# The text feed-forward as one stream with operands split in two parts

## What was changed

Every operand of the two products is split into a high part (a copy rounded to F32R) and a low part (the operand minus its high part). Each f32 product becomes three single F32R passes into the same PSUM bank: high weight with high data, high with low, low with high. ScalarE writes the high parts; VectorE writes the low parts of `x`, of `w1` and of the hidden tiles, and GpSimd those of `w2`. The loops over batches are unrolled into one stream of 32 units (batch, hidden tile): the up products run two units ahead of the down products, across batches. There are four PSUM banks for hidden tiles, three SBUF buffers, and two sets of output banks.

```diff
--- before.py
+++ after.py
@@ -3400,63 +3400,145 @@
 
 
 def relu_ffn(g, x, out, w1, w2, b1, b2, NF):
-
     nc = g.nc
+    TH = 3
+    units = [(b, f) for b in range(NB) for f in range(NF)]
+    HALF = NF // 2
     with ExitStack() as ctx:
         sc = Scope(nc, ctx, "tf")
-        hid = sc.sb("hid", [P, 2, S_TXT])
-        ps_h = [sc.ps(f"ps_h{j}", [P, 512]) for j in range(2)]
-        ps_y = sc.ps("ps_y", [P, KD, 512])
-        h_ready = sc.sem("h_ready")
-        hid_done = sc.sem("hid_done")
-        y_ready = sc.sem("y_ready")
-        y_used = sc.sem("y_used")
+        xs = [sc.sb(f"x{n}", [P, KD, 2, S_TXT], F32R) for n in range(2)]
+        w1s = [sc.sb(f"w1{n}", [P, KD, NF * P], F32R) for n in range(2)]
+        w2s = [sc.sb(f"w2{n}", [P, NF, D], F32R) for n in range(2)]
+        hid = sc.sb("hid", [P, TH, S_TXT])
+        hs = [sc.sb(f"h{n}", [P, TH, S_TXT], F32R) for n in range(2)]
+        ps_h = sc.ps("ps_h", [P, 4, 512])
+        ps_y = sc.ps("ps_y", [P, 2, KD, 512])
+        x_high = sc.sem("x_high")
+        x_low = sc.sem("x_low")
+        w1_high = sc.sem("w1_high")
+        w1_low = sc.sem("w1_low")
+        w2_high = sc.sem("w2_high")
+        w2_low = sc.sem("w2_low")
+        h_filled = sc.sem("h_filled")
+        h_taken = sc.sem("h_taken")
+        h_high = sc.sem("h_high")
+        h_low = sc.sem("h_low")
+        h_used = sc.sem("h_used")
+        y_taken = sc.sem("y_taken")
         block = ctx.enter_context(nc.Block())
 
-        def at(t, k, b):
-            return t[:, k, bass.ds(b * S_TXT, S_TXT)]
+        def of_batch(t, b):
+            return t[:, :, b * S_TXT:(b + 1) * S_TXT]
+
+        def w1_half(t, n):
+            return t[:, :, n * HALF * P:(n + 1) * HALF * P]
+
+        def w2_half(t, n):
+            return t[:, n * HALF:(n + 1) * HALF, :]
+
+        PASSES = ((0, 0), (0, 1), (1, 0))
 
         @block.tensor
         def _(pe):
-            def up(b, f):
-                pe.wait_ge(hid_done, b * NF + (f + 1))
+            mm_ = nc.tensor.matmul
+
+            def up(u):
+                b, f = units[u]
+                if f == 0:
+                    pe.wait_ge(x_low, b + 1)
+                if b == 0 and f % HALF == 0:
+                    pe.wait_ge(w1_low, f // HALF + 1)
+                if u >= 4:
+                    pe.wait_ge(h_taken, u - 3)
                 for k in range(KD):
-                    mm = nc.tensor.matmul(ps_h[f % 2][:], w1[:, k, f * P:(f + 1) * P], at(x, k, b),
-                                          start=(k == 0), stop=(k == KD - 1))
-                mm.then_inc(h_ready, 1)
-
-            with nc.tensor.Fori(0, NB) as b:
-                up(b, 0)
-                for f in range(NF):
-                    if f + 1 < NF:
-                        up(b, f + 1)
-                    if f == 0:
-                        pe.wait_ge(y_used, b + 1)
-                    pe.wait_ge(hid_done, b * NF + (f + 3))
-                    for m in range(KD):
-                        mm = nc.tensor.matmul(ps_y[:, m, :], w2[:, f, m * P:(m + 1) * P], hid[:, f % 2, :],
-                                              start=(f == 0), stop=(f == NF - 1))
-                mm.then_inc(y_ready, 1)
+                    for n, (a, c) in enumerate(PASSES):
+                        mm = mm_(ps_h[:, u % 4, :], w1s[a][:, k, f * P:(f + 1) * P], xs[c][:, k, b % 2, :],
+                                 start=(k == 0 and n == 0), stop=(k == KD - 1 and n == 2))
+                mm.then_inc(h_filled, 1)
+
+            def down(u):
+                b, f = units[u]
+                pe.wait_ge(h_low, u + 1)
+                if b == 0 and f % HALF == 0:
+                    pe.wait_ge(w2_low, f // HALF + 1)
+                if f == 0 and b >= 2:
+                    pe.wait_ge(y_taken, b - 1)
+                for m in range(KD):
+                    for n, (a, c) in enumerate(PASSES):
+                        mm = mm_(ps_y[:, b % 2, m, :], w2s[a][:, f, m * P:(m + 1) * P], hs[c][:, u % TH, :],
+                                 start=(f == 0 and n == 0), stop=(f == NF - 1 and n == 2))
+                mm.then_inc(h_used, 1)
+
+            up(0)
+            up(1)
+            for u in range(len(units)):
+                if u + 2 < len(units):
+                    up(u + 2)
+                down(u)
 
         @block.scalar
         def _(act):
-            nc.scalar.copy(hid[:, 0, 0:1], g.ident[:, 0:1]).then_inc(hid_done, 2)
-            with nc.scalar.Fori(0, NB) as b:
-                for f in range(NF):
-                    act.wait_ge(h_ready, b * NF + (f + 1))
-                    nc.scalar.activation(hid[:, f % 2, :], ps_h[f % 2][:], ACT.Relu,
-                                         bias=b1[:, f:f + 1]).then_inc(hid_done, 1)
+            ac = nc.scalar
+
+            def split_x(b):
+                if b >= 2:
+                    act.wait_ge(h_filled, (b - 1) * NF)
+                ac.copy(xs[0][:, :, b % 2, :], of_batch(x, b)).then_inc(x_high, 1)
+
+            split_x(0)
+            for n in range(2):
+                ac.copy(w1_half(w1s[0], n), w1_half(w1, n)).then_inc(w1_high, 1)
+            for n in range(2):
+                ac.copy(w2_half(w2s[0], n), w2_half(w2, n)).then_inc(w2_high, 1)
+            for u, (b, f) in enumerate(units):
+                act.wait_ge(h_filled, u + 1)
+                if u >= TH:
+                    act.wait_ge(h_low, u - TH + 1)
+                ac.activation(hid[:, u % TH, :], ps_h[:, u % 4, :], ACT.Relu, bias=b1[:, f:f + 1]).then_inc(h_taken, 1)
+                act.wait_ge(h_taken, u + 1)
+                if u >= TH:
+                    act.wait_ge(h_used, u - TH + 1)
+                ac.copy(hs[0][:, u % TH, :], hid[:, u % TH, :]).then_inc(h_high, 1)
+                if f == 1 and b + 1 < NB:
+                    split_x(b + 1)
+
+        @block.gpsimd
+        def _(pool):
+            for n in range(2):
+                pool.wait_ge(w2_high, n + 1)
+                nc.gpsimd.tensor_tensor(w2_half(w2s[1], n), w2_half(w2, n), w2_half(w2s[0], n).bitcast(F32),
+                                        ALU.subtract).then_inc(w2_low, 1)
 
         @block.vector
         def _(dve):
-            nc.vector.memset(out[:, 0, 0:1], 0.0).then_inc(y_used, 1)
-            dve.wait_ge(y_used, 1)
-            with nc.vector.Fori(0, NB) as b:
-                dve.wait_ge(y_ready, b + 1)
+            ve = nc.vector
+
+            def split_x(b):
+                dve.wait_ge(x_high, b + 1)
+                ve.tensor_tensor(xs[1][:, :, b % 2, :], of_batch(x, b), xs[0][:, :, b % 2, :].bitcast(F32),
+                                 ALU.subtract).then_inc(x_low, 1)
+
+            def take(b):
+                dve.wait_ge(h_used, (b + 1) * NF)
                 for m in range(KD):
-                    last = nc.vector.scalar_tensor_tensor(at(out, m, b), ps_y[:, m, :], b2[:, m:m + 1], at(x, m, b),
-                                                          ALU.add, ALU.add)
-                last.then_inc(y_used, 1)
+                    last = ve.scalar_tensor_tensor(of_batch(out, b)[:, m], ps_y[:, b % 2, m, :], b2[:, m:m + 1],
+                                                   of_batch(x, b)[:, m], ALU.add, ALU.add)
+                last.then_inc(y_taken, 1)
+
+            split_x(0)
+            for n in range(2):
+                dve.wait_ge(w1_high, n + 1)
+                ve.tensor_tensor(w1_half(w1s[1], n), w1_half(w1, n), w1_half(w1s[0], n).bitcast(F32),
+                                 ALU.subtract).then_inc(w1_low, 1)
+            for u, (b, f) in enumerate(units):
+                dve.wait_ge(h_high, u + 1)
+                ve.tensor_tensor(hs[1][:, u % TH, :], hid[:, u % TH, :], hs[0][:, u % TH, :].bitcast(F32),
+                                 ALU.subtract).then_inc(h_low, 1)
+                if f == 2 and b + 1 < NB:
+                    split_x(b + 1)
+                if f == 2 and b > 0:
+                    take(b - 1)
+            take(NB - 1)
 
 
 class AttentionTiles:
```

## What the kernel has to compute

```python
B, S, D, DFF = 4, 512, 256, 1024
h = layer_norm(x + attn_out, g1, beta1)
ff = jax.nn.relu(h @ w1.T + b1) @ w2.T + b2
return layer_norm(h + ff, g2, beta2)
```

## The kernel as it stood

| | us |
|---|---|
| median of 3 runs | 2802.45 (2800.17 to 2806.13) |
| the profiled execution: its own time | 2800.31 |
| the profiled execution: its span | 2798.5 |
| TensorE busy in the span | 2334.9 (83%) |
| VectorE / ScalarE / GpSimd busy | 1268.4 / 824.7 / 665.2 |

### Profiler output for the unedited kernel

One profiled execution on the slowest core, in us unless ns is written; L12 is line 12 of the kernel. 1 busy time (PEld: TensorE's weight loads), 2 busy tenths in 40 slices (PEclk: granted clock), 3 DMA queues, 4 the chain that ended last, 5 costly groups with the idle time before them and its releaser, 6 DMA issues. The chain is left out here.

```text
span 2798.5 us, 33454 instructions
## 1 busy us (share of the span) xinstructions
PE 2334.9 (83%) x12418; PEld 1578.3 (56%) x12418; DVE 1268.4 (45%) x2278; ACT 824.7 (29%) x1614; POOL 665.2 (24%) x809
## 2 busy tenths in 40 slices
PE   4999889777776778599978966899988897699995
PEld 3444334445554556499866744555544675466664
DVE  4777620365553466476343233444423553422222
ACT  1555512132231322443133422322314222122221
POOL 4011020333332334532102742000011100122222
PEclk7999989878888688699978977999978997699998
DMA  3000000020000312100030240000000004411113
GB/s 80 1 1 1 1 30 0 15 14 1 1 1 1 89 36 58 50 1 1 1 119 18 95 112 16 1 1 1 1 11 25 1 1 144 163 33 33 35 29 108
DMA packets 48983, 93.01 MB, mean 33 GB/s; under 512 B 17938, under 2 KB 33310, under 8 KB 47040
## 3 DMA queue, kind: packets, MB, share of 16 engines
q1 hardware_dynamic: 30120, 55.52, 6.2%
q0 software_dynamic: 15456, 26.42, 3.9%
q10 hardware_dynamic: 3256, 9.00, 1.1%
HBM read 68.13 MB, written 22.78 MB: 32 GB/s over the span
## 5 line engine op out<-in xcount | busy, mean ns | idle before, releaser
L652 PE MATMUL m_ps<-m_w,m_xt 128*128 (+1 forms) x744 | 293.9, 536 | 0.4 <-issue 0.4
L1009 DVE TENSOR_TENSOR m_hid<-m_act_g,m_ps 128x229 f32<-128x229 f32 (+1 forms) x168 | 64.6, 384 | 365.8 <-ACT m_act_g L822 365.8
L652 PEld LDWEIGHTS m_ps<-m_w,m_xt 128*128 128x128 f32 (+1 forms) x744 | 134.8, 192 | 102.0 <-issue 86.6
L686 PE MATMUL m_ps<-m_w,m_ht 114*128 (+2 forms) x744 | 179.0, 381 | 2.1 <-ACT m_y L843 1.5
L3087 DVE TENSOR_REDUCE ta_mx<-ta_ps_s 128x2 f32<-128x1024 f32 x128 | 150.7, 1219 | 48.1 <-PE ta_ps_s L2930 48.0
L1807 PE MATMUL sb_ps<-sb_uh,s_abc 128*128 128x276 f32 x768 | 152.9, 296 | 5.9 <-POOL sb_ul L1913 5.9
L759 POOL DMA_INDIRECT s_y<-m_y,m_slot x84 | 83.0, 989 | 292.0 <-ACT m_y L843 292.0
L3045 ACT ACTIVATE ta_pt<-ta_ps_s 128x1024 f32<-128x1024 f32 x128 | 124.6, 1023 | 67.4 <-PE ta_ps_s L2946 66.7
L686 PEld LDWEIGHTS m_ps<-m_w,m_ht 114*128 114x128 f32 (+2 forms) x744 | 133.0, 190 | 18.4 <-issue 3.4
L1807 PEld LDWEIGHTS sb_ps<-sb_uh,s_abc 128*128 128x128 f32 x768 | 124.7, 192 | 7.2 <-POOL sb_ul L1913 3.9
L822 ACT ACTIVATE m_act_g<-m_ps 128x229 f32<-128x229 f32 (+2 forms) x186 | 65.5, 352 | 194.3 <-PE m_ps L652 194.3
(11 more groups left out here) (756 smaller groups left out, 5155.6 us busy)
## 6 DMA issues: line engine op xcount, KB each, us to landing
m_w<-in_m_w SPq DMA_DIRECT2D x8, 2144.0 KB, 8.9
m_w<-in_m_w SPq DMA_DIRECT2D x1, 5120.0 KB, 20.8
f_w<-in_f_w SPq DMA_DIRECT2D x27, 128.0 KB
tx_w<-in_L_txt_w SPq DMA_DIRECT2D x2, 1024.0 KB
s_rows<-f_rows SPq DMA_DIRECT2D x2, 1008.0 KB
s_extra<-f_zero SPq DMA_DIRECT2D x1, 2016.0 KB
s_rows<-m_rows ACTq DMA_DIRECT2D x6, 336.0 KB
s_rows<-g_xn ACTq DMA_DIRECT2D x6, 336.0 KB
```

What stands on the lines that cost most here:

```text
L652: mm = nc.tensor.matmul(ps[0:n, u_bank(q, c), 0:2 * (f1 - f0)], xt[q % 2][:, k, 0:n], both[:, :, k, f0:f1], start=(k == 0), stop=(k == KD ...
L686: mm = nc.tensor.matmul(ps[0:n, Y_BANK, 0:D], ht[q % 2][0:FT[f], f, 0:n], of[0:FT[f], f * D:(f + 1) * D], start=(f == 0), stop=(f == NF - 1))
L1009: v.tensor_tensor(hid[q % 2][:, f0:f1], act_g[q % len(act_g)][:, f0:f1], ps[:, u_bank(q, c), f1 - f0:2 * (f1 - f0)], ALU.mult).then_inc(hi ...
```

## On the chip

Change in run time: -0.79%.

| | us |
|---|---|
| before, median of 6 runs | 2801.31 (2796.54 to 2812.04) |
| after, median of 6 runs | 2780.85 (2775.30 to 2782.73) |
| ratio after to before | 0.9921, 95% interval 0.9902 to 0.9940 |
| profiled execution after: its own time / its span | 2775.30 / 2773.5 |

The change makes the kernel 0.6% to 1.0% faster, 20.5 us by the medians.

A forecast was written before the change was run, and what follows sets the result against it. The prediction took the text feed-forward to be bound by TensorE. Passes -25 us and start +3.5 us summed to about -21.5 us, with later stages unchanged, giving 2,781 us, range 2,774 to 2,789 us.

The forecast's parts named there:

- TensorE bounds the stage.: Text feed-forward, 389.50 to 502.80 us: TensorE busy in every microsecond of its middle at clock 1.00; stage 113.3 us.
- 384 passes of 0.218 us, 84 us instead of 109, 25 us less.: Feed-forward matmuls: 384 single passes over 512 columns replace 256 passes of 0.43 us, saving 25 us.
- The start adds 3.5 us, two copies and a subtraction.: Before the first matmul: two ScalarE copies, about 1.07 us each, and VectorE's subtraction, about 1.4 us, hidden behind nothing.
- The slow-clock start costs about 3 us in both.: First passes of the feed-forward run at the slow clock, costing about 3 us before and after the change.
- In the stream neither ScalarE nor VectorE stops TensorE.: Per unit of twelve passes, 2.6 us: ScalarE needs two operations of 0.69 us, VectorE one or two of 0.7.
- The last additions stay as they are.: End of the feed-forward stage: the closing additions are unchanged, adding no term to the sum.
- Single passes may hold the clock at 1.2 GHz.: Rival: waits keep the clock low, 384 passes of 0.43 us take 165 us, kernel near 2,858 us; slower: 0.05.

## Review

### Why the prediction was right

The main cause of the measured gain is that a product of 512 columns costs TensorE three passes of 0.2267 us, 0.68 us, in place of two f32 passes of 0.429 us, 0.858 us. Over the 128 products that is 22.8 us of TensorE, in a stage where TensorE sets the length. It is shown from both sides. With the new order of work, the unrolled loops and the new buffers, but f32 products, the kernel took 0.9992 of the time before (interval 0.9977 to 1.0007), and the run of matmuls was 112.9 us where it had been 113.2. With one of the three passes left out of every product, the run of matmuls fell from 89.5 to 63.3 us and the kernel took 0.9829 of the time before (0.9793 to 0.9866).

Point by point:

- **"TensorE bounds the stage."** Right. It is busy in every microsecond of the middle before and after, at a granted clock of 1.00.
- **"384 passes of 0.218 us, 84 us instead of 109, 25 us less."** The mechanism was right, the term mis-sized at both ends. A pass takes 0.2267 us, so 384 take 87.0 us, 3 us more than forecast, against 109.8 for 256 f32 passes (the prediction's own 256 passes of 0.43 us make 110 us, not 109): 22.8 us less. The prediction had two bounds, 0.215 (half an f32 pass) and 0.232 (the 0.125 us of F32R passes over 276 columns in another stage of the kernel, scaled by columns), and leaned to the lower one. A fixed part reconciles the two: 276 columns at 2.4 GHz are 0.115 us, so those passes carry 0.010 us beyond their columns. With the up products done in passes of 256 columns, these started 0.120 us apart, 0.0133 us beyond. Had the 0.010 us been added to 512 / 2400 = 0.213, the estimate would have been 0.223.
- **"The start adds 3.5 us, two copies and a subtraction."** The size is nearly right, the path is not, and that is luck. ScalarE's first operation was 0.38 us ahead of the first matmul and is now 3.58 us ahead, 3.2 us more: one cast of 1.04 us and two subtractions of 1.2 us, one behind the other. The second copy, which the prediction counted, runs beside the first subtraction; the second subtraction, which it left out, takes its place.
- **"The slow-clock start costs about 3 us in both."** Off by 1.5 us. The clock rose 6.1 us after the first matmul before and 2.9 us after it now, a loss of 3.0 and 1.5 us. It is not shown to be an effect of the change: with the same split and the order of work of before, TensorE began with the same twelve passes and the clock rose after 5.4 us, and two other kernels with F32R passes showed 4.5 and 5.4 us.
- **"In the stream neither ScalarE nor VectorE stops TensorE."** Right but for one wait at the start, and the order of work is what makes it so. With the split but one hidden tile ahead, as before, TensorE waited at the ends of the batches, seven times at 1.10 us. The run of matmuls was 98.4 us in place of 89.5; 7.7 us of the difference are these waits, most of the rest the clock. The kernel took 0.9953 of the time before (0.9939 to 0.9968), beside 0.9921 (0.9902 to 0.9940) with the stream. The one wait that is left, 0.45 us of idle TensorE and 0.7 us in all, is for the low part of the first hidden tile: VectorE's subtraction took 1.81 us beside GpSimd's and 0.69 us elsewhere. The prediction had no term for it.
- **"The last additions stay as they are."** Right, 1.41 us in both.
- **"Single passes may hold the clock at 1.2 GHz."** It did not happen: 1.00 from about 394 us to the end of the stage.

The sum was -21.5 us for the stage. The trace shows -20.6 from ScalarE's first operation to the last addition: -22.8 by the passes, +3.2 by the start, and about -1 by the clock (-1.5) and the wait (+0.7) together. The passes gained 2.2 us less than predicted, and the early rise of the clock in this one trace gave back part. Without it the sum would have missed by 2.4 us, so part of its closeness is luck, and the interval of the measured difference, 17 to 27 us, cannot tell the two apart.

On the distance of passes, the Trainium skill, page "TensorE: Matmul & The Clock Gate", section "Back-to-back issue gap", gives N / 2.4 + 2.5 ns as the warm gap of an isolated matmul over N columns. By that rule 384 passes of 512 columns would take 82.9 us, an estimate from that page. The f32 passes here agree with it if each is counted as 1,024 columns (0.429 us, 2 ns over 0.4267). The F32R passes do not: in this stream they are 13.4 ns above their columns, and the measurement decides.

### What to carry to other kernels

Where TensorE is busy all through a stage of f32 products, price each product by its passes: three F32R passes of 512 columns were 0.68 us against 0.858 us, and the work of splitting cost 3.2 us ahead of the first product and next to nothing behind it, since other engines had room. Look then at the chain that feeds each product (here ReLU, cast and subtraction, 2.3 us) and put enough passes between its two ends; with one group fewer at the two ends of each batch the same split gave back about 8 of 24 us. Take a pass's price from two sizes, a part by the columns and a fixed part, and not from one size scaled.

### What the runs showed of the hardware that was not expected

- Passes of F32R products started 0.2267 us apart at 512 columns and 0.120 us apart at 256, in both cases 0.0133 to 0.0134 us beyond the columns at 2.4 GHz. At the granted clock 0.50 the same passes started 0.427 and 0.213 us apart, which is the columns at 1.2 GHz and nothing more. F32 passes of the same stage were 0.429 us apart at the full clock, 0.002 us beyond twice their columns.
- From the first matmul of this stage to the rise of the granted clock from 0.50 to 1.00 it took 2.9, 4.5, 5.4, 5.4, 5.5 and 6.1 us in six traces with TensorE idle for several microseconds ahead of it. Half of the difference between the longest and the shortest, 1.6 us, is how far this alone moves the stage from trace to trace.
- VectorE's subtraction of 512 columns took 0.69 us by itself. Beside GpSimd's subtraction for `w2` it took 1.8, 1.8, 1.8 and 2.6 us in the four traces that have both, and each time it ended 0.5 to 0.6 us after GpSimd's, as if it had waited for it. No run took GpSimd's subtraction away, so the cause is not shown.
